# Quantization chain: the last four half-width products as two full-width ones in another order

**Profiler page.** One profiled execution on the slowest core, in us unless ns is written; L12 is line 12 of the kernel. 1 busy time (PEld: TensorE's weight loads), 2 busy tenths in 40 slices (PEclk: granted clock), 3 DMA queues, 4 the chain that ended last, 5 costly groups with the idle time before them and its releaser, 6 DMA issues.

```text
span 4166.3 us, 29267 instructions; the slowest of 8 cores (4139.7 to 4166.3 us)
## 1 busy us (share of the span) xinstructions
PE 1845.2 (44%) x6864; PEld 683.9 (16%) x6864; DVE 2494.7 (60%) x4478; ACT 1179.6 (28%) x1684; POOL 54.1 (1%) x104
## 2 busy tenths in 40 slices
PE   1444444445434355344555434444444444444444
PEld 0211111111111021111212221111111111111111
DVE  2275674765746647566463107777766777777776
ACT  4332332323313334133341342222222222222221
POOL 0000000000000000000000000000000000000000
PEclk9855556555565555655558556666666666666666
DMA  2011011010110101101004330000000000000000
GB/s 87 31 31 46 23 34 35 31 46 17 36 38 26 51 14 28 44 21 49 15 23 162 111 106 6 10 11 10 11 11 11 10 11 10 11 10 11 11 11 5
DMA packets 49095, 131.47 MB, mean 32 GB/s; under 512 B 8610, under 2 KB 16930, under 8 KB 48803
## 3 DMA queue, kind: packets, MB, share of 16 engines
q1 hardware_dynamic: 39012, 95.51, 7.8%
q0 software_dynamic: 9920, 34.09, 2.0%
HBM read 95.50 MB, written 34.08 MB: 31 GB/s over the span
## 4 chain that ended last, share of the span: by engine, by line
DVE 47%; PE 25%; issue 9%; ACT 9%; DMA 8%; DVEq 1%; SPq 0%; ACTq 0%; POOLq 0%
PE psO L1063 4%; PE psAB L484 3%; PE psCD L484 3%; PE psAB L1084 2%; DVE qbmF L151 2%; DVE quE L176 2%; DVE qcA L217 2%; DVE qcA L201 2%; DVE qcB L210 2%; DVE qcB L192 2%; PE psAB L1092 2%; DVE qtE L194 2%; DVE qtE L212 2%; DVE qcC L203 2%; PE psO L651 2%
## 5 line engine op out<-in xcount | busy, mean ns | idle before, releaser
L651 PE MATMUL psO<-PT,vaug 128*65 128x512 bf16 x512 | 268.7, 627 | 299.8 <-DVE PT L642 218.7
L1063 PE MATMUL psO<-wdqT,hqT_t 128*128 128x512 bf16 x704 | 301.6, 603 | 214.8 <-ACT hqT_t L1051 214.8
L176 DVE TENSOR_TENSOR quE<-qxs,qr 128x1024 f32<-128x1024 f32 (+1 forms) x68 | 81.2, 1194 | 260.2 <-ACT qxs L154 255.4
L629 ACT ACTIVATE PT<-psAB,nb 128x1024 bf16<-128x1024 f32 x160 | 177.6, 1110 | 134.3 <-PE psAB L608 134.3
L1017 PE MATMUL psT<-idn_b,xqb 128*128 128x128 bf16 x128 | 16.2, 306 | 438.6 <-DVE xqb L240 438.6
L484 PE MATMUL psAB<-wqkvp,xlT 128*128 128x384 bf16 x512 | 110.8, 368 | 201.7 <-DVE wqkvp L473 201.6
L642 DVE TENSOR_TENSOR PT<-PT,mskb 128x512 bf16<-128x512 bf16 x128 | 48.5, 420 | 247.7 <-ACT PT L629 247.7
L151 DVE TENSOR_REDUCE qbmF<-xl2c 128x32 f32<-128x512 f32 x32 | 21.8, 682 | 249.5 <-ACT xl2c L1002 249.5
L608 PE MATMUL psAB<-QTr,KTr 64*128 64x512 bf16 x320 | 164.7, 617 | 10.7 <-ACT KTr L574 10.7
L750 PE MATMUL psT<-idn_b,attokn 128*64 128x128 bf16 x256 | 33.0, 310 | 305.9 <-DVE attokn L741 286.0
L608 PE MATMUL psCD<-QTr,KTr 64*128 64x512 bf16 x320 | 166.6, 623 | 0.0
(11 more groups left out here) (159 smaller groups left out, 4401.8 us busy)
## 6 DMA issues: line engine op xcount, KB each, us to landing
wstg<-wqkv SPq DMA_DIRECT2D x8, 1536.0 KB, 8.5
wfE<-wg SPq DMA_DIRECT2D x22, 512.0 KB, 3.8
wfE<-wu SPq DMA_DIRECT2D x22, 512.0 KB, 3.8
x_a<-x SPq DMA_DIRECT2D x16, 512.0 KB, 3.4
wfE<-wd SPq DMA_DIRECT2D x16, 512.0 KB, 4.0
x_c<-x SPq DMA_DIRECT2D x16, 512.0 KB, 3.4
xscr<-x1b POOLq DMA_DIRECT2D x16, 512.0 KB, 2.9
x_t<-xscr SPq DMA_DIRECT2D x16, 512.0 KB, 3.7
```

What stands on the lines that cost most here:

```text
L176: return v.tensor_tensor(qu.ap()[:, 0:F].rearrange("p (b k) -> p b k", k=16), xsq.ap()[:, 0:F].rearrange("p (b k) -> p b k", k=16), rbb, A ...
L629: c.activation(PT[:, sl:sl + 2, :], ps[:], AFT.Exp, bias=nb12.ap(), scale=0.125)),
L651: return te.matmul(av_banks[abk], vaug.ap()[:, kcp, hh, :], PT[:, kcp % 4, :], start=(kcp == 0), stop=(kcp == nkc - 1), skip_group_check=True)
L1063: ins = te.matmul(psO[:, nh * 512:(nh + 1) * 512], hqT_t.ap()[:, j, :], wdqT.ap()[:, j, nh * 512:(nh + 1) * 512], start=(j == 0), stop=(j ...
```

**Timings so far.**

| what | value |
|---|---|
| time, median | 4158.3 us |
| span of the profiled execution | 4166.3 us (its time is this slowest core's) |
| DVE busy | 2494.7 us, 60% |
| PE busy | 1845.2 us, 44% |
| ACT busy | 1179.6 us, 28% |
| share of DVE in the chain that ended last | 47% |
| idle of PE before L651 (PT times V) | 299.8 us, 218.7 of it ended by the mask L642 on DVE |
| idle of DVE before L1116 (hmat) | 167.3 us, ended by up L1110 on ACT, 43 times of 96 |

**Computes.**

```python
# attention sublayer: x = x + attn(layernorm(x)), 16 heads of 64, causal, RoPE
# feed-forward sublayer, blocks of 16 along the last dimension:
def fp4_quant_dequant(x):
    xb = x.reshape(shape[:-1] + (shape[-1] // BLOCK, BLOCK))
    scale = jnp.max(jnp.abs(xb), axis=-1, keepdims=True) / 6.0
    scale = jnp.maximum(scale, jnp.float32(1e-12))
    xn = xb / scale
    idx = jnp.searchsorted(_MID, jnp.abs(xn))
    q = _GRID[idx] * jnp.sign(xn) * scale
    return q.reshape(shape)
...
    gate = fp4_linear(x, w_gate)        # both operands through fp4_quant_dequant
    y = fp4_linear(x, w_up)
    h = jax.nn.silu(gate) * y
    return fp4_linear(h, w_down)
```

**Patch.** The scale is multiplied with the sign first, over all F columns and into qt_; then qa is multiplied with that. The wait for the sign moves from the last step to the one before. It applies to all three uses of `quant_chain`.

```diff
         def c3f(v):
-            F2 = F // 2
-            nb2 = nb // 2
-            v.tensor_tensor(
-                qc_.ap()[:, 0:F2].rearrange("p (b k) -> p b k", k=16),
-                qa.ap()[:, 0:F2].rearrange("p (b k) -> p b k", k=16),
-                sh.ap()[:, 0:nb2].unsqueeze(2).broadcast_to([128, nb2, 16]),
+            return v.tensor_tensor(
+                qt_.ap()[:, 0:F].rearrange("p (b k) -> p b k", k=16),
+                s2.ap()[:, 0:F].rearrange("p (b k) -> p b k", k=16),
+                sh.ap()[:, 0:nb].unsqueeze(2).broadcast_to([128, nb, 16]),
                 Alu.mult)
-            return v.tensor_tensor(
-                qb_.ap()[:, 0:F2].rearrange("p (b k) -> p b k", k=16),
-                qa.ap()[:, F2:F].rearrange("p (b k) -> p b k", k=16),
-                sh.ap()[:, nb2:nb].unsqueeze(2).broadcast_to([128, nb2, 16]),
-                Alu.mult)
-        vf = sch.add("vector", c3f, waits=[(sDVE, ve)], inc=sDVE)
+        vf = sch.add("vector", c3f, waits=[(sDVE, ve), (sACT, as2)],
+                     inc=sDVE)
 
         def c3g(v):
-            F2 = F // 2
-            v.tensor_tensor(dst.ap()[:, doff:doff + F2],
-                            qc_.ap()[:, 0:F2], s2.ap()[:, 0:F2], Alu.mult)
-            return v.tensor_tensor(dst.ap()[:, doff + F2:doff + F],
-                                   qb_.ap()[:, 0:F2],
-                                   s2.ap()[:, F2:F], Alu.mult)
-        return sch.add("vector", c3g, waits=[(sDVE, vf), (sACT, as2)],
-                       inc=sDVE)
+            return v.tensor_tensor(dst.ap()[:, doff:doff + F],
+                                   qa.ap()[:, 0:F], qt_.ap()[:, 0:F],
+                                   Alu.mult)
+        return sch.add("vector", c3g, waits=[(sDVE, vf)], inc=sDVE)
```

**Outcome.** Run time went down by 0.51%.

The changed kernel takes 4127.2 us (median of 23 runs), the kernel before 4152.6 us (median of 22 runs beside it). The ratio is 0.9949, with a 95% interval of 0.9932 to 0.9965: some 21 us less (15 to 28). The medians differ by 25.4 us; the ratio gives less because it weighs all these runs, and in six of the 23, at 4140 to 4165 us, the cores of one die had a lower granted clock, as cores 0 to 3 also had in the profiled execution of before (0.62 against 0.63). The kernel before had shown 4158.3 us before the prediction; against its 22 runs the forecast of 4127 us is a gain of 26 us, not of 31.

A forecast was written before the change was run, and what follows sets the result against it. The prediction took DVE's in-order quantization chains to lie on the path, in the feed-forward partly hidden by hmat's wait for up. Savings of 12 us (weight chains) and 20 us (feed-forward) made 32 us: 4127 us, range 4116 to 4146.

The forecast's parts named there:

- the path runs through DVE's chains in both stages: Attention: the PT mask directly follows the chain, ending 218.7 us of PE idle; feed-forward: chain end releases hmat, or up does.
- a bf16 operand beside an f32 one changes no rate: Both new products at the chain's end: expected 1.23 us for 1024 columns and 0.69 us for 512, like all-f32 ones.
- The wait for the sign: End of the chain: ACT starts the sign at 1004.18 us, the product at 1015.92, so moving the wait up costs nothing.
- The saving per chain: Chain's tail: 2.68 us becomes 2.47 in attention, 0.21 saved; 1.61 becomes 1.41 for 512 columns, 0.20 saved.
- The weight stage: 68 weight chains at 0.21 us each: 14 us saved, some 12 us of them on the path.
- The feed-forward: 16 tiles of 8 chains at 0.20 us: 26 us saved, of which about 6.5 chains of 8 count, 20 us.
- swallow one and a half chains of eight: Feed-forward tile: third and fifth of six hmat wait for up, the fifth 0.62 us, absorbing the preceding chain's saving.
- The rival: Bf16 tile times f32 broadcast runs 1.5 times as long: 0.6 us more in attention, 0.35 in feed-forward; no separate chance given.
- The sum of 32 us: Whole kernel: 12 us from the weight chains on the path plus 20 us from the feed-forward, giving 4127 us.

**Why the prediction was right, and what was wrong in its sum.**

The main cause of the outcome is the number of DVE instructions. The change lets each of the 196 quantization chains end in two full-width products instead of four half-width ones, and each instruction saved is worth 0.07 us, though the elements stay the same: from the last common step to the work behind the chain 4.01 us became 3.87 us. With whole products in the old order the kernel took 4126.94 us, ratio 0.9952; with the new order cut in halves 4153.79 us, ratio 1.0002; the change has 0.9949. The order of the factors is therefore worth nothing measurable; the number of instructions makes the gain, directly and, in the feed-forward, through what PE does behind the shorter chain. Eight quarter products instead of four halves cost 41 us, so the effect also holds in the other direction.

What DVE's rows show is a slope and a fixed part: an operation that waits for nothing starts 0.61 us after one of 512 columns and 1.14 us after one of 1024, so 512 columns cost 0.53 us and each instruction 0.07 to 0.08 us on top. The Trainium skill, "Vector Engine (DVE) Microarchitecture Reference", section "Measured stream behaviour on trn2", gives 1.0417 ns for a column and about 75 ns for an instruction, measured there on integer streams; these f32 traces agree, by the spacings just named.

Point by point, with the forecast's own steps:

- That the path runs through DVE's chains in both stages was right. With the change in the 68 weight chains alone the kernel took 4143.47 us, 9 us less by the ratio; with it in the 128 feed-forward chains alone 4130.52 us, 20 us less. Neither stage hides it. The two add up to more than the 21 us of the whole, within their intervals.
- That a bf16 operand beside an f32 one changes no rate was right: 1225 ns for the product of sign and scale, 1225 for the product behind it.
- The wait for the sign moved from the last step to the one before, and the forecast let that cost nothing, because the sign is ready long before. This was the step that failed. The sign is indeed ready (ACT starts it at 1003.67 us for 1.05 us, the product starts at 1015.47), but a second wait on a step costs about 0.07 us even if satisfied. Before, that cost stood inside the stretch that the forecast measured (from the first product on), after the change in front of it, so it was counted as saved. The saving per chain was put at 0.21 and 0.20 us and is 0.14. Four such waits more made the kernel some 47 us slower than the change, 0.06 us each, and a chain of 512 columns 0.28 us longer. The price could be read before: the half product that waits for DVE and the sign had 11.1 us of idle time in 60 starts, 0.18 us each, the one that waits for DVE alone 6.3 us, 0.10 each.
- The weight stage was put at 12 us, of 14 us in its 68 chains, and gives 7 to 10; 68 x 0.14 is 9.5, so what the chains save reaches the time about whole, and the saving per chain was too high.
- The feed-forward was put at 20 us and gives 18 to 22, but by other terms. The forecast let hmat, the product of silu and up that follows a chain, swallow one and a half chains of eight in its wait for up, 4.8 us in all; by the medians of the eight cores that wait grew by 2.5 us. What the forecast lacked is PE's part: PE had the higher clock more often (0.70 of full speed over the stretch instead of 0.68), the last four down products of a tile took 1.29 us on average instead of 1.63 (core 4), and the wait of outb, the tile's last step, for them fell from 44.1 to 38.5 us in 15 tiles. An overstated saving per chain and an unforeseen gain of the clock offset each other, which was luck.
- The rival, a mixed product 1.5 times as long and a kernel at about 4200 us, did not occur.

The sum of 32 us was taken from a time of 4158.3 us, and the runs beside the change have 4152.6 us; from these the sum would have given 4121 us. That the predicted time of 4127 us met the measured 4127.2 us is luck to that extent. The gain by the ratio, 21 us (15 to 28), is two thirds of the forecast one; by the medians it is 25 us.

**What to carry to other kernels.**

On a chain of dependent DVE operations that sets the time, count the instructions: splitting an operation whose halves nobody consumes separately costs about 0.07 us a piece, and reordering the factors cost and gained nothing here. Compare two versions from the last instruction that both share to the first one behind, and not from the changed instruction, since idle time that a wait causes stands in front of it. A second wait on a step was not free even when long satisfied: compare the idle time before steps with one wait and with two in the profile of the kernel before.

**What the runs showed of the hardware that was not expected.**

- A DVE step that waits for a second semaphore, satisfied over 10 us before, starts 0.17 to 0.18 us after the one before it ended, and 0.10 us with one wait. It was seen in the product that waits for the sign, wherever that wait stood (the second product before and with the old order, the first in the change), and in three pairs of comparisons and the sum behind them when the wait was put there (some 47 us in all).
- A shorter chain on DVE raised the clock granted to PE in the feed-forward from 0.68 to 0.70 and a longer one, in quarters, lowered it to 0.66. The last four down products of a tile, the same work each time, took 1.29 us on average with a chain of 7.41 us, 1.63 with 7.55, 1.80 with 7.69 and 1.87 with 7.83 (core 4). So each 0.14 us in a chain moved outb's wait by 0.1 to 0.4 us per tile besides. Before the last stretch of a tile PE alternates between products of the next chunk and waiting for the chain (its transposes of the quantized h waited 252.4 us for DVE before the change). Why exactly the clock is higher there was not isolated: PE's work is the same and only its distances in time have changed.
